# Adjacency behind the first quarter of the input, and weight parts split on VectorE instead of GpSimd

**Trace summary.** The page is one execution under the profiler, slowest core; times in us unless marked ns, Lnnn a source line. Parts: engine busy times, 40 slices in busy tenths (PEclk is TensorE's granted clock), DMA queues, the critical chain, the costliest instruction groups (busy, mean ns, idle before and its releaser), DMA issues. The chain is left out here.

```text
span 1317.8 us, 17659 instructions
## 1 busy us (share of the span) xinstructions
PE 1011.6 (77%) x4731; PEld 822.2 (62%) x4731; DVE 920.9 (70%) x2519; ACT 836.2 (63%) x1578; POOL 502.0 (38%) x596
## 2 busy tenths in 40 slices
PE   1795658734999999962478788998888995749996
PEld 1564337622878788751367676677887875638775
DVE  6565868894666667642577773977888777748886
ACT  3684757585888888752244443977778774636663
POOL 1254630003777777615777740021222112312221
PEclk9898875555999999976689898999999995559998
DMA  5498002102899889874233110000000000035561
GB/s 202 157 317 291 0 17 65 49 1 77 241 267 262 265 262 293 228 148 121 83 83 113 51 33 0 1 1 1 0 1 0 1 0 3 1 97 154 162 175 55
DMA packets 67800, 140.93 MB, mean 107 GB/s; under 512 B 14256, under 2 KB 43456, under 8 KB 59904
## 3 DMA queue, kind: packets, MB, share of 16 engines
q0 software_dynamic: 21616, 82.86, 22.8%
q1 hardware_dynamic: 46096, 57.04, 13.0%
HBM read 100.29 MB, written 39.58 MB: 106 GB/s over the span
## 5 line engine op out<-in xcount | busy, mean ns | idle before, releaser
L916 POOL DMA_INDIRECT e_xt<-token_rows,slot_token x156 | 161.3, 1034 | 177.3 <-POOLq L90 130.1
L1482 ACT ACTIVATE g_gates<-bank,lb 128x512 f32<-128x512 f32 (+1 forms) x252 | 141.6, 646 | 60.9 <-PE bank L262 57.3
L1000 DVE TENSOR_TENSOR e_hL<-e_hf,e_hH 128x512 fp32r<-128x512 f32 x156 | 108.1, 693 | 99.4 <-ACT e_hH L950 94.0
L1458 POOL CAST g_xsL<-HL 128x512 fp32r<-128x512 f32 (+1 forms) x56 | 48.8, 874 | 244.1 <-PE bank L262 176.1
L1157 POOL DMA_INDIRECT f_y<-slot_rows,pos x128 | 123.7, 966 | 39.0 <-issue 39.0
L946 ACT ACTIVATE e_hf<-bank,e_bias 128x512 f32<-128x512 f32 x156 | 108.0, 692 | 17.9 <-PE bank L262 7.8
L260 PE MATMUL bank<-g_xsH,lwL 128*128 128x512 f32 (+1 forms) x204 | 75.3, 369 | 19.9 <-ACT g_xsH L1491 18.1
L950 ACT ACTIVATE e_hH<-bank,e_bias 128x512 fp32r<-128x512 f32 x117 | 80.3, 686 | 0.0
L261 PE MATMUL bank<-g_xsL,lwH 128*128 128x512 f32 (+1 forms) x204 | 73.8, 362 | 0.0
L262 PE MATMUL bank<-g_xsH,lwH 128*128 128x512 f32 (+1 forms) x204 | 73.6, 361 | 0.0
L260 PE MATMUL bank<-e_hH,e_w 128*128 128x512 f32 x156 | 62.5, 400 | 12.4 <-DVE e_hL L1000 12.2
(11 more groups left out here) (369 smaller groups left out, 3338.2 us busy)
## 6 DMA issues: line engine op xcount, KB each, us to landing
e_w<-split_parts POOLq DMA_DIRECT2D x39, 1024.0 KB, 6.8
split_parts<-b_parts SPq DMA_DIRECT2D x16, 1024.0 KB, 5.0
last_w<-last_parts POOLq DMA_DIRECT2D x32, 512.0 KB, 4.8
slot_rows<-e_yt SPq DMA_DIRECT2D x39, 256.0 KB, 4.8
b_raw<-in_tosplit SPq DMA_DIRECT2D x16, 512.0 KB, 5.9
XT<-in_x_tm SPq DMA_DIRECT2D x4, 1024.0 KB, 8.0
token_rows<-d_xt SPq DMA_DIRECT2D x16, 256.0 KB, 2.3
last_parts<-e_parts SPq DMA_DIRECT2D x8, 512.0 KB, 6.6
```

Source lines behind the costliest of these rows:

```text
L916: pool.indirect_dma_start(out=xt[:, j % XR, k, :], out_offset=None, in_=xs, in_offset=bass.IndirectOffsetOnAxis(ap=res.slot_token[:, c:c + ...
L1000: dve.tensor_tensor(hL[:, c % R, :], hf[:, c % 2, :], hH[:, c % R, :].bitcast(F32), ALU.subtract).then_inc(lod, 1)
L1458: pool.tensor_copy(w.shaped(xsL[:, v % XR, 0:w.n]), w.tokens(res.HL, g, c, s).bitcast(F32))\
L1482: ins = act.activation(gates[:, k % GR, gate, 0:w.n], ps[4 * u + gate][:, 0:w.n], ACT.Tanh if gate == 2 else ACT.Sigmoid, bias=res.lb[:, o ...
```

**Timings so far.**

- median of 3 runs: 1325.7 us (1319.78 to 1330.19)
- the profiled execution: 1319.37 us, span 1317.8 us
- busy: PE, DVE, ACT, POOL: 77%, 70%, 63%, 38%
- `prepare`: to about 37.1 us
- `first_graph`: about 37.9 to 131 us
- batch statistics on VectorE (L365) that wait for the tile of xL at 89.23: 96.13 to about 97.33 us
- GpSimd's last piece (L311): 124.04 to 126.39 us
- the one slow xL (L354), at 49.23 us, beside GpSimd: 2.10 us

**Computes.**

```python
x = x + gnn0(layernorm(x), adj, ...)   # below
x = x + ffn0(layernorm(x), ...)        # 8 experts, top 2 of each token
x = x + gnn1(layernorm(x), adj, ...)   # two graph layers, four LSTMs
x = x + ffn1(layernorm(x), ...)        # 8 experts, two per batch, layer norm

def gnn0(features, A, W1, b1, g1, be1, W2, b2, g2, be2):
    A_norm = A + eye(n)
    deg = sum(A_norm, axis=0) + sum(A_norm, axis=1) - diagonal(A_norm)
    dinv = rsqrt(deg)
    A_hat = A_norm * dinv[:, None] * dinv[None, :]
    agg = einsum('nm,bmd->bnd', A_hat, features)
    h = relu(batchnorm(agg.reshape(-1, d) @ W1.T + b1, g1, be1))
    return batchnorm(h @ W2.T + b2, g2, be2).reshape(b, n, -1)
```

**Modification.**

`prepare` issues adjacency behind the first input quarter. VectorE's statistics and moments are cut into quarters and placed between the steps of the degree chain. GpSimd makes gwL and the last two blocks of ahL, on a semaphore of its own; ScalarE makes gwH before ahH. In `first_graph` GpSimd's program is removed, and VectorE subtracts right behind its cast.

```diff
-            for c in range(4):
+            def load_x(c):
                 g = slice(c * B, (c + 1) * B)
                 sp.dma_start(res.xt[:, g, :], d["x_tm"][:, g, :]).then_inc(xin[c], 16)
+
+            load_x(0)
             sp.dma_start(anat[:], d["adj"]).then_inc(ain, 16)
             sp.dma_start(at[:], d["adjT"]).then_inc(ain, 16)
+            for c in range(1, 4):
+                load_x(c)
...
+            pool.wait_ge(hi, 1)
+            pool.tensor_tensor(res.gwL[:], raw[:], res.gwH[:].bitcast(F32), ALU.subtract).then_inc(lo2, 1)
+            for k in range(2, K):
+                pool.wait_ge(hi, k + 2)
+                pool.tensor_tensor(res.ahL[:, k, :], ahat[:, k, :], res.ahH[:, k, :].bitcast(F32),
+                                   ALU.subtract).then_inc(lo2, 1)
...
-            for c in range(4):
+            def x_stats(c):
                 dve.wait_ge(xin[c], 16)
                 for k in range(c * B, (c + 1) * B):
                     dve.bn_stats(st[:, k, :], res.xt[:, k, :]).then_inc(stt, 1)
-            dve.wait_ge(stt, B * K)
-            for k in range(B * K):
-                dve.bn_aggr(mv[:, k, :], st[:, k, :]).then_inc(mvs, 1)
+
+            def x_moments(c):
+                dve.wait_ge(stt, (c + 1) * B)
+                for k in range(c * B, (c + 1) * B):
+                    dve.bn_aggr(mv[:, k, :], st[:, k, :]).then_inc(mvs, 1)
+
+            x_stats(0)
+            x_moments(0)
+            x_stats(1)
+            x_moments(1)
             dve.wait_ge(plus, 2 * K)
...
+            x_stats(2)
             dve.wait_ge(sdegs, 1)
...
+            x_moments(2)
+            x_stats(3)
             dve.wait_ge(dbc, 1)
             for k in range(K):
                 dve.scalar_tensor_tensor(ahat[:, k, :], at[:, k, :], dinv[:, k:k + 1], ps[0][:, :],
                                          ALU.mult, ALU.mult).then_inc(ah, 1)
-            for k in range(K):
-                dve.wait_ge(hi, k + 1)
+            x_moments(3)
+            for k in range(2):
+                dve.wait_ge(hi, k + 2)
                 dve.tensor_tensor(res.ahL[:, k, :], ahat[:, k, :], res.ahH[:, k, :].bitcast(F32),
                                   ALU.subtract).then_inc(lo, 1)
-            dve.wait_ge(hi, K + 1)
-            dve.tensor_tensor(res.gwL[:], raw[:], res.gwH[:].bitcast(F32), ALU.subtract).then_inc(lo, 1)
...
-        @block.gpsimd
-        def _(pool):
-            def weights_lo(t, u):
-                pool.wait_ge(whi, t + 1)
-                pool.tensor_tensor(parts[:, u, 1, :], raw[:, u, :], parts[:, u, 0, :].bitcast(F32),
-                                   ALU.subtract).then_inc(wlo, 1)
-
-            staggered(pool, B, [(weights_lo, 0)])
...
                 dve.tensor_copy(parts[:, u, 0, :], raw[:, u, :]).then_inc(whi, 1)
+                dve.wait_ge(whi, t + 1)
+                dve.tensor_tensor(parts[:, u, 1, :], raw[:, u, :], parts[:, u, 0, :].bitcast(F32),
+                                  ALU.subtract).then_inc(wlo, 1)
 
             staggered(dve, B, [(x_lo, 0), (agg_lo, 1), (stats, 2), (weights_hi, 1)])
```

More of the change, by code:

```diff
@@ L142, in prepare @@
         bin_, bsum = sem("bias_in"), sem("bias_sums")
-        lo = sem("lo")
+        lo, lo2 = sem("lo"), sem("lo_by_gpsimd")
         stt = sem("stt")
@@ L233, in _ @@
             act.activation(sdeg[:, :], deg[:, :], ACT.Sqrt).then_inc(sdegs, 1)
+            act.wait_ge(win, 16)
+            act.activation(res.gwH[:], raw[:], ACT.Copy).then_inc(hi, 1)
             for k in range(K):
@@ L236, in _ @@
                 act.activation(res.ahH[:, k, :], ahat[:, k, :], ACT.Copy).then_inc(hi, 1)
-            act.wait_ge(win, 16)
-            act.activation(res.gwH[:], raw[:], ACT.Copy).then_inc(hi, 1)
             act.wait_ge(cst, 2)
```

**Forecast.** The change acts on the first 125 us of 1317.8: VectorE, nearly always busy, bounds preparation, and its path to xL, which TensorE awaits, the loop. Terms -1.5 + 1 - 1 - 2.5, about -4 us, give 1321.5 us, range 1314 to 1329.

**After the run.** The kernel now needs 0.51% less time.

| | before | after |
|---|---|---|
| median | 1326.99 us (20 runs, 1316.11 to 1343.32) | 1318.97 us (20 runs, 1313.60 to 1326.68) |
| the profiled execution | 1319.37 us, span 1317.8 us | 1313.60 us, span 1312.0 us |
| first weight piece issued | 37.95 us | 36.16 us |
| second graph stage starts on VectorE | 131.28 us | 127.01 us |
| from there to the end of the span | 1186.5 us | 1185.0 us |

The ratio is 0.9949, with a 95% interval of 0.9929 to 0.9969: 6.8 us less, and at least 4.1 us. (6.8 is 0.0051 times 1327.) The medians hold every execution and differ by 8.0 us; every ratio here leaves out executions over 1.5% above the fastest of the same kernel, in this comparison the one of the kernel before that took 1343.32 us. Timed again beside other executions of the kernel before, the changed kernel had a ratio of 0.9926, 0.9881 to 0.9971.

The account below looks back on a forecast made before the run.

Parts of the forecast that it names:

- one term of the loop: Graph loop: VectorE's path through cast, subtraction and xL was to take 5.02 us a tile instead of 4.95.
- Preparation: Preparation stage, VectorE: 27.2 us of old work less 1.9 plus 3.9 gives 35.1, 1 to 2 us earlier; summed as -1.5.
- relieved of 1.9 us of work: Preparation: VectorE gives away two ahL subtractions and gwL, 1.9 us.
- The idle time behind the late second quarter: Preparation: second input quarter slips to about 14 us, so VectorE idles some 3.9 us after its first quarter.
- GpSimd's slower subtractions: Preparation: together with a late quarter, these can eat part of the 1 to 2 us gain; no size given.
- The beginning of the loop: Fill of the graph loop: wins about 1 us, since xL no longer stands 2.10 us beside GpSimd.
- The loop itself: Graph loop: 5.02 instead of 4.95 us a tile, 1 us more in 16 tiles.
- the sum over the path: Graph loop: from xL's end at 89.92 over matmuls, evacuation, statistics, cast, subtraction and xL to 99.97, against 99.83 before.
- The predicted loss of 1 us: Graph loop: the new subtraction stands ahead of xL, just where the wait was, costing 1 us over 16 tiles.
- The end of the loop: Last weight piece: its store should start 2 to 3 us earlier, summed as -2.5 us.
- The one way to a slower kernel: Graph loop: VectorE's 1024-wide subtraction takes GpSimd's 2.4 us; each tile gains about 0.6 us, kernel about 1332 us.

**Why the prediction was right, and what it did not see.**

The prediction was 1321.5 us, 4 us less than before; measured were 1318.97 us against 1326.99, ratio 0.9949 with an interval of 0.9929 to 0.9969. That is within its range and its class; the 4 us (0.997) lie at the small edge of what was measured. The mechanism held in its outline. Two terms of the preparation were off in opposite directions, and one term of the loop was a little too dear.

**Main cause.** The change shortens the first two stages, most of it at their ends, by 4.3 us in the two traces (3.6 to 4.4 over three traces of the kernel before and two of the changed one): the second graph stage starts at 127.01 us instead of 131.28. The middle of the graph loop gives nothing, since VectorE's new subtraction of 1.22 us takes the place of a wait of the same size for the weight load.

**Preparation, predicted 1.5 us earlier, measured 1.8.** That this comes out so near is in part luck. VectorE was to be relieved of 1.9 us of work, two blocks of ahL and gwL. From its first instruction to its last, less its idle time, it was relieved of 0.7 us only (27.05 us before, 26.34 changed), the price of gwL alone. The two ahL that it kept took 2.56 us beside GpSimd's two, and all four had taken 2.49 alone: each ended 0.55 us behind one of GpSimd's, so each stood for it. The idle time behind the late second quarter was forecast at 3.9 us and was 3.08, against 4.1 us of gaps before that are now filled: 1.0 us gained where 0.2 were forecast. The prediction did name GpSimd's slower subtractions as a risk, but gave them no price.

**The beginning of the loop, predicted 1 us earlier, measured 1.1, and not kept.** The third xL took 2.10 us beside GpSimd and takes 0.69 without it, so it ends 2.9 us earlier, 1.8 of which come from the preparation. The fourth xL then starts only 0.7 us earlier and the fifth 1.9, because the subtraction now stands between the cast and xL (1.85 us from cast to xL instead of 0.76).

**The loop itself, predicted 5.02 us a tile instead of 4.95.** It took 4.93: the sum over the path was 0.09 us a tile too long. The reason held. With VectorE subtracting only half of each piece, two tiles took 9.29 us instead of 9.87, all transfers unchanged, so the subtraction is on the path and the transfer rate is not. With GpSimd subtracting only half in the kernel before, two tiles took 9.2 us in the mean instead of 9.9, and the waits for the load fell from 15.2 us in all to 5.6, so most of that wait was the latency of two buffers. The predicted loss of 1 us did come, but once and at once, at the fourth xL, and not bit by bit over 16 tiles: the third xL ends 2.9 us earlier, the fifth xL and the last gL start 1.9 us earlier.

**The end of the loop, predicted 2.5 us, measured 2.4.** Behind the last gL, 1.2 us are gained up to the last cast, which had waited 1.55 us for its load and waits no longer, and 1.2 us behind it, where the subtraction takes 1.23 us instead of 2.35. The one way to a slower kernel that the prediction priced, 2.4 us for VectorE's subtraction, did not come: it takes 1.22.

**What the prediction did not see** is that GpSimd can cost VectorE time in more than one xL, and that the parts of the change depend on each other for it. The new preparation with the old loop was slower, 1333.3 us against 1323.8, and its second graph stage started at 139.81 us. There GpSimd's subtraction and the fourth xL were recorded 0.01 us apart, as in the kernel before, but GpSimd's went first: xL took 2.91 us instead of 0.69, and every second one behind it stood too. Behind that preparation, moving the subtraction to VectorE is worth 12.8 us (139.81 to 127.01). That it was the order of the two operations is shown both ways. With the same preparation and loop, but GpSimd waiting for xL, all xL took 0.69 us and the second stage started at 130.44. In the kernel before, with xL delayed by 0.4 us of statistics that nobody reads, every xL from the fourth took 2.7 us and the second stage started at 137.83.

The Trainium skill, page "SBUF — State Buffer", section "SBUF: two separate sides", says that VectorE and GpSimd share a pair of ports as an exclusive lock, taken for a whole instruction by whichever starts first, and that a VectorE operation with two SBUF inputs needs it against a GpSimd operation that reads SBUF. This case's traces agree: with GpSimd first, xL, with two SBUF inputs, ends at 55.85 us, behind a GpSimd instruction that ended at 55.30; gL, whose first input is in PSUM, keeps 0.69 us beside GpSimd (at 55.15 us in the kernel before, GpSimd being busy from 54.13 to 57.09). Which of the two started first is not seen in the records at this distance: GpSimd's is 5, 2 and 2 ns ahead in three traces in which xL won, and 8 ns ahead in the one in which it lost.

**What stays open.** The stages account for 4.3 us, the ratio for 6.8, with an interval that reaches down to 4.1. From the start of the second stage to the end, traces of the same kernel before took 1186.5, 1185.6 and 1192.6 us and two of the changed kernel 1185.0 and 1191.6, so a rest of 2.5 us can't be found there. The lead itself is kept: the first `e_parts` on ScalarE, some 240 us behind the start of the second stage, is at 370.99, 370.23 and 370.92 us in the kernel before and at 366.86 and 367.38 in the changed one. From there to VectorE's first `lb` two traces of the changed kernel already differ by 5.7 us (234.3 and 240.0).

One likely part is that the kernel before sometimes loses the same tie. Of its 103 timed executions 40 took over 1327.5 us. Of 72 of the kernels in which the stall can't occur (the changed one, its loop behind the old preparation, GpSimd held behind xL, VectorE at half) or is cut to less than half (GpSimd at half), none did; the bound was set afterwards, just above their slowest, 1327.37. Two variants timed together on one chip point the same way. There the new preparation with GpSimd held behind xL was 8 us faster than the kernel before, though its second stage starts only 0.8 us earlier in the traces. And the kernel before with xL delayed was as fast as the kernel before as it stands, though its second stage starts 6.6 us later. Both fit if the kernel before, at a median of 1330.83 us, lost the tie there more often than not. But in three traces it won the tie each time, so this is argued and not shown; that the long part behind the two stages spreads more in one kernel than in another is not excluded.

**What to carry to other kernels.**

Before moving work between VectorE and GpSimd, look at what each does while the other reads SBUF, and in which order they start: a loop in which the two started within 0.01 us of each other became 8.5 us longer here with an edit ahead of it. Work given to GpSimd is no relief for VectorE where both then subtract from SBUF at once: two of four ahL given away saved nothing. Measure the parts of a change apart; one that loses alone, as the preparation did here, may be good once the other has removed the collision. And a wait that an engine shows before a critical operation is room only until the released work is put in the same place: a subtraction of 1.22 us behind a cast that had waited 1.17 us gave nothing in the loop, while its gain came where the loop ends and no next load is waited for.

**What was not expected of the hardware.**

- Two instructions recorded 2 to 8 ns apart, GpSimd's first each time, went either way: xL ahead in the three traces of the kernel before, GpSimd ahead with the new preparation alone. It cost the loser up to 2.2 us (xL 2.91 us instead of 0.69) or 0.6 us (GpSimd 2.96 instead of 2.39).
- The record of the loser includes its standing: an instruction of 2.9 us here is 0.69 us of work, and it ends 0.55 us behind the one that it stood for.
- In the one trace in which every second xL stood, TensorE's granted clock fell to 0.50 twice within the loop, and a step between casts that took 5.4 to 5.6 us took 7.20. The same busy share, 2.50 of 5 us, was followed by 1.00 at 79 us and by 0.50 at 90 us.
- The same code differed by 7 us in the medians of two comparisons on two chips (1323.79 and 1330.83 us).
